# A transformer layer on eight cores: V by Strassen products on the odd cores, Wo's first block in halves, and the branch turned round

**Profile.** The page is one execution under the profiler, slowest core; times in us unless marked ns, Lnnn a source line. Parts: engine busy times, 40 slices in busy tenths (PEclk is TensorE's granted clock), DMA queues, the critical chain, the costliest instruction groups (busy, mean ns, idle before and its releaser), DMA issues.

```text
span 1606.1 us, 27890 instructions; the slowest of 8 cores (1591.0 to 1606.1 us)
## 1 busy us (share of the span) xinstructions
PE 1557.3 (97%) x10054; PEld 931.2 (58%) x10054; DVE 849.9 (53%) x1556; ACT 524.2 (33%) x827; POOL 128.5 (8%) x178
## 2 busy tenths in 40 slices
PE   4899999999978999999999999999999999999998
PEld 2555565555544445677777777777777544444443
DVE  4444454454534357577777777877777423212111
ACT  2544454454543103245454535354444000000000
POOL 0010010000000640000000000000000100000000
PEclk9999999999989999999999999999999999999999
DMA  9398597595796846344444444444443897656210
GB/s 236 83 147 133 107 152 129 88 153 105 118 121 115 178 88 210 97 86 70 77 77 73 78 80 80 80 80 80 80 80 66 162 208 154 144 100 159 59 53 28
DMA packets 136446, 177.15 MB, mean 110 GB/s; under 512 B 102000, under 2 KB 102000, under 8 KB 130288
## 3 DMA queue, kind: packets, MB, share of 16 engines
q0 software_dynamic: 24992, 112.73, 39.7%
q1 hardware_dynamic: 111312, 62.55, 18.5%
HBM read 236.06 MB, written 18.87 MB: 159 GB/s over the span
## 4 chain that ended last, share of the span: by engine, by line
PE 91%; DMA 5%; DVE 2%; SPq 1%; issue 0%; ACT 0%; DVEq 0%; ACTq 0%
PE PS L1469 36%; PE PS L1528 21%; PE PS L1300 21%; PE PS L1399 6%; DMA AR<-x 3%; PE PS L1373 2%; PE PS L1345 2%; DMA AR<-AR 2%; PE PS L1432 2%; SPq L610 1%; PE PS L1246 1%; PE PS L1319 1%; DVE BNS L798 0%; DVE AR L818 0%; DVE AR L1091 0%
## 5 line engine op out<-in xcount | busy, mean ns | idle before, releaser
L1469 PE MATMUL PS<-AR 128*128 128x384 bf16 (+1 forms) x4704 | 576.6, 286 | 0.7 <-DVE AR L1091 0.3
L1469 PEld LDWEIGHTS PS<-AR 128*128 128x128 bf16 x4704 | 424.1, 98 | 153.2 <-issue 1.2
L1300 PE MATMUL PS<-AR 128*128 128x384 bf16 (+1 forms) x2112 | 394.6, 344 | 13.4 <-DMA AR<-wkp 6.9
L1528 PE MATMUL PS<-AR 128*128 128x512 bf16 x1584 | 342.0, 379 | 0.0
L1300 PEld LDWEIGHTS PS<-AR 128*128 128x128 bf16 x2112 | 205.5, 99 | 177.4 <-issue 23.1
L1528 PEld LDWEIGHTS PS<-AR 128*128 128x128 bf16 x1584 | 154.9, 98 | 186.7
L1209 ACT ACTIVATE AR<-AR,SM 128x2048 bf16<-128x2048 bf16 x82 | 160.0, 2011 | 0.0
L1153 ACT ACTIVATE AR<-PS,SM 128x1152 bf16<-128x1152 f32 (+2 forms) x144 | 112.9, 791 | 141.0 <-DVE SM L833 124.5
L833 DVE TENSOR_REDUCE SM<-PS 128x1 f32<-128x1152 f32 (+2 forms) x144 | 109.5, 816 | 82.4 <-PE PS L1349 82.4
L1032 DVE TENSOR_TENSOR PS<-PS,AR 128x512 f32<-128x512 f32 x36 | 25.2, 699 | 240.6 <-PE PS L1528 240.5
L1214 ACT ACTIVATE AR<-PS 128x384 f32<-128x384 f32 x84 | 38.9, 489 | 319.0 <-PE PS L1469 176.9
(11 more groups left out here) (79 smaller groups left out, 1066.9 us busy)
## 6 DMA issues: line engine op xcount, KB each, us to landing
AR<-wgp POOLq DMA_DIRECT2D x44, 512.0 KB, 6.4
AR<-wup POOLq DMA_DIRECT2D x44, 512.0 KB, 6.3
AR<-wdp POOLq DMA_DIRECT2D x8, 1664.0 KB, 32.6
AR<-x SPq DMA_DIRECT2D x9, 1024.0 KB, 18.2
AR<-x POOLq DMA_DIRECT2D x9, 1024.0 KB, 8.0
x<-AR SPq DMA_DIRECT2D x9, 1024.0 KB, 4.5
AR<-x SPq DMA_DIRECT2D x36, 256.0 KB, 5.4
y<-AR SPq DMA_DIRECT2D x36, 256.0 KB, 3.5
```

What stands on the lines that cost most here:

```text
L1300: mm = t.matmul(out, lhs, rhs, start=(c == 0), stop=(c == NCH - 1))
L1469: mm = t.matmul(out, w[:, c * 128:(c + 1) * 128], h[:, c, ca:cb], start=(c == 0), stop=(c == 7))
L1528: mm = t.matmul(ring(j), m.a[k][:, tt * 128:(tt + 1) * 128], m.wd[dm % 2][p][:, (k - k0) * 512:(k - k0 + 1) * 512], start=(k == 0), stop=( ...
```

**Old kernel.**

| what | value |
|---|---|
| median of the runs | 1607.69 us |
| the profiled execution, its own time | 1607.64 us |
| its slowest span (core 4) | 1606.1 us |
| spans of cores 0 to 7 | 1596.7, 1600.3, 1591.4, 1598.0, 1606.1, 1602.5, 1591.0, 1598.0 us |
| TensorE busy, core 4 | 1557.3 us, 97% |
| VectorE, ScalarE, GpSimd busy, core 4 | 53%, 33%, 8% |
| core 4, 460 to 480 us: TensorE busy, clock, DMA share | 13.13 us, 0.76, 1.22 |
| core 4, 480 to 500 us: the same | 12.27 us, 0.82, 0.75 |
| core 5, 220 to 330 us: TensorE, VectorE, ScalarE, GpSimd busy | 110.00, 55.49, 47.62, 5.29 us |
| core 5, loads of Wv, issue to landing, least, median, most | 6.9, 13.5, 31.2 us |

**Computes.**

```python
S, D, H, HID = 2048, 2048, 16, 5632
n = layernorm(x)                                  # x is (4, S, D), float32
Q = (n @ Wq.T + bq) * 128 ** -0.25                # K in the same way
V = n @ Wv.T + bv
attn = softmax(where(causal, Q @ K.T, -inf))      # for each head
x = x + (attn @ V) @ Wo.T + bo
n = layernorm(x)
gate = silu(n @ ((wq_gate - 128) * s_gate[:, None]).T)
up = n @ ((wq_up - 128) * s_up[:, None]).T
x = x + (gate * up) @ ((wq_down - 128) * s_down[:, None]).T
```

**Modification.** On odd cores the second and third column blocks of V are made two token tiles at a time. The 2 x 2 blocks (two tiles by two halves of the 2048 inputs; two halves of the inputs by two halves of 256 columns) are multiplied with seven products of 8 matmuls of 256 columns, 56 in all, where 32 of 512 columns stood. They come in four units per pair: two products each in the first three, one in the last. GpSimd makes five sums of token blocks per pair; VectorE makes five sums of weight blocks per column block, two of them in place, in slots 2 to 4 of heads 0 and 4; ScalarE copies two products per pair to float32, and VectorE adds up the results with eight additions. Eight units go into each of heads 0 to 7. The last block's load moves from the end of head 8 to the end of head 7, and the load of bo from head 5 to head 8 on odd cores. On all cores the second half of Wo's first block is loaded one loop turn later, behind the Wk load of head 15. The branch tests for odd cores first, on every engine.

```diff
+        self.units = sorted(self.pj, key=self.pj.get)
+        self.npa = sum(f[0] != "s" for f in self.units)
+        self.pairs = [f for f in self.units if f[0] == "s" and f[2] % 4 == 0]
...
+        vs = []
+        for b in range(1, 3 if self.halves else 4):
+            if b in self.vpairs:
+                vs += [("s", b, i) for i in range(2 * self.nt)]
+            else:
+                vs += [("v", b, i) for i in range(self.nt)]
...
+         weigh=False, dmask=[1, 2, 3, 5, 6, 7, 9, 10, 11, 12],
+         vpairs=[]),
...
-         vshare=[4, 4, 4, 4, 3, 3, 3, 3, 4, 4, 4, 4, 4, 8, 8],
+         vshare=[8, 8, 8, 8, 8, 8, 8, 8, 4, 4, 4, 4, 5, 5, 6],
...
-         wv_at={(h, "end"): [(b, q) for q in range(4)] for h, b in ((-1, 1), (3, 2), (8, 3))}, weigh=True,
-         dmask=list(range(9))),
+         wv_at={(h, "end"): [(b, q) for q in range(4)] for h, b in ((-1, 1), (3, 2), (7, 3))}, weigh=True,
+         dmask=list(range(9)), vpairs=[1, 2]),
...
+        def pool_combine(g, r, m, n):
+
+            _, b, u = r.pairs[n]
+            i = u // 2
+            a11, a12, a21, a22 = (h_block(r, m, t, k) for t in (i, i + 1) for k in range(2))
+            if n == 0:
+                wait_ln(g, r, r.nt)
+            for x, (p, q, op, unit) in enumerate(((a11, a12, ALU.add, 0), (a21, a22, ALU.add, 1), (a11, a22, ALU.add, 2),
+                                                  (a21, a11, ALU.subtract, 2), (a12, a22, ALU.subtract, 3))):
+                if n:
+                    _, b0, u0 = r.pairs[n - 1]
+                    g.wait_ge(pj_mm, r.pj[("s", b0, u0 + unit)] + 1)
+                out = m.hc[x].rearrange("p (c t) -> p c t", c=8, t=128)
+                g.tensor_tensor(out, p, q, op).then_inc(hc_cb, 1)
...
+                if 2 * h < len(r.pairs):
+                    pool_combine(g, r, m, 2 * h)
                 g.wait_ge(pj_mm, r.pj[("k", h + 1, r.kp - 1)] + 1)
                 load_wk(g, m, h + 2)
+                if h == H - 3:
+                    load_wo(g, m, 0, (1,))
                 next_wv(g, r, m, h, "k")
                 g.wait_ge(pj_mm, r.q_last(h + 1) + 1)
                 load_wq(g, m, h + 2)
                 next_wv(g, r, m, h, "q")
+                if 2 * h < len(r.pairs):
+                    pool_combine(g, r, m, 2 * h + 1)
                 next_wv(g, r, m, h, "end")
-                if h == 5:
+                if h == (8 if r.vpairs else 5):
                     g.dma_start(out=m.bo, in_=bo_in.ap()).then_inc(c_bob, 16)
                 if h in EARLY[:r.early]:
                     load_early(g, r, m, EARLY.index(h))
                 if h == 12:
 
                     if not r.first:
-                        g.wait_ge(pj_mm, r.pj[("v", 3, r.nt - 1)] + 1)
+                        g.wait_ge(pj_mm, r.pj[r.v_end(3)] + 1)
                     g.wait_ge(av_mm, r.avn[(11, len(r.groups) - 1)] + 1)
-                    load_wo(g, m, 0)
+                    load_wo(g, m, 0, (0,))
...
+        def dve_wv_sum(v, m, b, x):
+
+            b11, b12, b21, b22 = (wv_block(m, k, n) for k in range(2) for n in range(2))
+            s1, s6, s7 = (w.rearrange("p (c j) -> p c j", c=8, j=256) for w in m.vw)
+            for q in range(4):
+                v.wait_ge(wvl[q], 16 * (b + 1))
+            if x in (1, 3):
+                v.wait_ge(vw_sm, 5 * (b - 1) + x)
+            out, p, q, op = ((s6, b11, b12, ALU.add), (b12, b12, b22, ALU.subtract), (s7, b21, b22, ALU.add),
+                             (b21, b21, b11, ALU.subtract), (s1, b11, b22, ALU.add))[x]
+            v.tensor_tensor(out, p, q, op).then_inc(vw_sm, 1)
+
+        def v_out(m, b, i, n):
+
+            return m.vt[b % 2][:, i * 512 + n * 256:i * 512 + (n + 1) * 256]
+
+        def dve_v_unit(v, r, m, f):
+
+            _, b, u = f
+            n, i, done = r.pair_of(f), u // 4 * 2, 8 * r.pair_of(f)
+            r1, r2 = m.vr
+
+            def half(unit, side):
+                x = bank(proj_bank(r, r.pj[("s", b, u // 4 * 4 + unit)]))
+                return x[:, side * 256:(side + 1) * 256]
+
+            v.wait_ge(pj_mm, r.pj[f] + 1)
+            if u % 4 == 0:
+                v.wait_ge(vm_cp, 2 * n + 1)
+                v.tensor_tensor(v_out(m, b, i, 1), r2, half(0, 1), ALU.add).then_inc(vm_ad, 1)
+            elif u % 4 == 1:
+                v.wait_ge(vm_cp, 2 * n + 2)
+                v.tensor_tensor(v_out(m, b, i + 1, 0), r1, half(1, 1), ALU.add).then_inc(vm_ad, 1)
+                v.wait_ge(vm_ad, done + 2)
+                v.tensor_tensor(r1, r1, half(0, 1), ALU.subtract).then_inc(vm_ad, 1)
+                v.tensor_tensor(r2, r2, half(1, 1), ALU.subtract).then_inc(vm_ad, 1)
+            elif u % 4 == 2:
+                v.wait_ge(vm_ad, done + 3)
+                v.tensor_tensor(r1, r1, half(2, 0), ALU.add).then_inc(vm_ad, 1)
+                v.wait_ge(vm_ad, done + 4)
+                v.tensor_tensor(r2, r2, half(2, 0), ALU.add).then_inc(vm_ad, 1)
+                v.wait_ge(vm_ad, done + 6)
+                v.tensor_tensor(v_out(m, b, i + 1, 1), r2, half(2, 1), ALU.add).then_inc(vm_ad, 1)
+            else:
+                v.wait_ge(vm_ad, done + 5)
+                v.tensor_tensor(v_out(m, b, i, 0), r1, half(3, 0), ALU.add).then_inc(vm_ad, 1)
...
-                    for kind, dm, tt in r.ends(k, part):
-                        if kind == "o":
-                            dve_o_part(v, r, m, dm, tt)
+                    for f in r.ends(k, part):
+                        if f[0] == "o":
+                            dve_o_part(v, r, m, f[1], f[2])
+                        elif f[0] == "s":
+                            dve_v_unit(v, r, m, f)
+                    for b in r.vpairs:
+                        at = {(2, 0): 0, (2, 1): 1, (3, 0): 2, (3, 1): 3, (4, 0): 4}
+                        if (k - 4 * (b - 1) * r.ns, part) in at:
+                            dve_wv_sum(v, m, b, at[(k - 4 * (b - 1) * r.ns, part)])
...
+        def act_v_unit(a, r, m, f):
+
+            n, unit = r.pair_of(f), f[2] % 4
+            a.wait_ge(pj_mm, r.pj[f] + 1)
+            if n:
+                a.wait_ge(vm_ad, 8 * n)
+            a.activation(m.vr[1 - unit], bank(proj_bank(r, r.pj[f]))[:, 0:256], AF.Identity).then_inc(vm_cp, 1)
+
         def act_proj(a, r, m, f):
             kind, h, part = f
+            if kind == "s":
+                if part % 4 < 2:
+                    act_v_unit(a, r, m, f)
+                return
...
+        def wait_copied(t, r, f):
+
+            if f[0] == "s":
+                t.wait_ge(vm_ad, 8 * r.pair_of(f) + (3, 4, 7, 8)[f[2] % 4])
+            else:
+                t.wait_ge(pj_ev, r.copied(f))
+
+        def pe_v_piece(t, r, m, f, piece):
+
+            _, b, u = f
+            n, unit, i = r.pj[f], u % 4, u // 4 * 2
+            if piece == 0:
+                wait_copied(t, r, r.units[n - 3])
+                t.wait_ge(vw_sm, 5 * (b - 1) + (2, 4, 5, 5)[unit])
+                t.wait_ge(hc_cb, 5 * r.pair_of(f) + (1, 2, 4, 5)[unit])
+            s1, s6, s7 = (w.rearrange("p (c j) -> p c j", c=8, j=256) for w in m.vw)
+            d12, d21 = wv_block(m, 0, 1), wv_block(m, 1, 0)
+            hs5, hs2, hs1, hs6, hs7 = (x.rearrange("p (c t) -> p c t", c=8, t=128) for x in m.hc)
+            products = (((h_block(r, m, i, 0), d12), (hs5, wv_block(m, 1, 1))),
+                        ((h_block(r, m, i + 1, 1), d21), (hs2, wv_block(m, 0, 0))),
+                        ((hs1, s1), (hs6, s6)),
+                        ((hs7, s7),))[unit]
+            total = 8 * len(products)
+            for q in range(total * piece // r.cut, total * (piece + 1) // r.cut):
+                lhs, rhs = products[q // 8]
+                c = q % 8
+                out = bank(proj_bank(r, n))[:, q // 8 * 256:(q // 8 + 1) * 256]
+                mm = t.matmul(out, lhs[:, c, :], rhs[:, c, :], start=(c == 0), stop=(c == 7))
+            if piece == r.cut - 1:
+                mm.then_inc(pj_mm, 1)
...
         def pe_program(t):
-            with t.If(t.partition_id() % 2 == 0):
+            with t.If(t.partition_id() % 2 == 1):
+                pe_share(t, ROLES[1], last)
+            with t.Else():
                 pe_share(t, ROLES[0], first)
-            with t.Else():
-                pe_share(t, ROLES[1], last)
```

More of the change, by code:

```diff
@@ L54 @@
     dmask: list
+    vpairs: list
     def __post_init__(self):
@@ L110, in __post_init__, with copied, pair_of, v_end @@
         self.oseq += [(3, tt, 0) for tt in range(self.no)]
+    def copied(self, f):
+        return sum(x[0] != "s" for x in self.units[:self.pj[f] + 1])
+    def pair_of(self, f):
+        return self.pairs.index((f[0], f[1], f[2] // 4 * 4))
+    def v_end(self, b):
+        return ("s", b, 2 * self.nt - 1) if b in self.vpairs else ("v", b, self.nt - 1)
     def width(self, j):
@@ L131, in q_of @@
         last = (max(tiles) * 128 + 127) // self.qw
-        return max(self.pj[("q", h, p)] for p in range(first, last + 1))
+        return [("q", h, p) for p in range(first, last + 1)]
```

(81 more changed lines are left out.)

**Effect.** New time over old: 1.055, so slower.

The kernel became slower: median 1696.24 us (1693.07 to 1716.95, 6 runs) against 1607.84 us (1603.05 to 1612.83, 6 runs), a ratio of 1.055 with a 95% interval of 1.0522 to 1.0577. The profiled execution took 1697.36 us.

A forecast was written before the change was run, and what follows sets the result against it. The slower of even and odd cores sets the end. Even core 4 reaches about 1595; odd cores go 1602.5 minus 13.9, plus 5 to 7 given back, near 1595; with 1.5 to the run's time, about 1597 us, range 1587 to 1609.

The forecast's parts named there:

- 5 to 7 us given back: Odd cores: VectorE's extra additions before row maxima and its wait for Wv were to return 5 to 7 us of the saving.
- the little room in softmax: Odd cores' attention: softmax was said to have little room, as TensorE already waits 9.5 us for exponentials.
- the wait for Wv: VectorE in slot 2 of heads 0 and 4 waits for all four Wv quarters, landing after median 13.5, up to 31.2 us.
- GpSimd's sums fit beside this: Odd cores: GpSimd's sums were to fit beside the other work, each half-pair being made one pair ahead; no cost given.
- The rival of the forecast: VectorE and GpSimd hold up softmax in every slot of heads 0 to 7, over 20 us, odd cores 1615; slower had 0.09.
- The saving of 13.9 us of TensorE time: Odd cores' V: each tile pair falls from 7.27 to 6.40 us; 16 pairs save 13.9 us, 1602.5 to 1588.6.
- The step on the even cores: Wo's second half behind head 15's Wk removes much of 14.6 us waiting and later clock loss; core 4 to about 1595.
- the halves and the branch: Wo's first block split around head 15's Wk, to help even cores; turned branch on all cores under 2 us either way.

**Why the prediction was wrong.**

The forecast was 1597 us with 1587 to 1609 us as range, and 0.77 for faster. The time was 1696.24 us.

- **The main cause.** In heads 0 to 7 of the odd cores softmax runs as a chain from slot to slot (scores, VectorE's row maximum, ScalarE's exponential, the next scores), and VectorE works strictly in its order. The change put two delays into that order. GpSimd's sums of token blocks block VectorE's scaling of the probabilities: one took 7.46 us where it takes 0.75 us, until the last sum of a burst was over. And VectorE's additions wait for copies that ScalarE makes only after its exponential, 2.00 us idle in one slot of core 3; over the 16 pairs VectorE stood idle for 31.1 us before the addition behind the second copy, on each odd core. Heads 0 to 7 grew from 333.5 to 419.9 us, by 86.4 us, against 88.4 us that the run lost. With GpSimd's sums after the first pair cut to an eighth they took 401.6 us, with the copies moved from ScalarE to VectorE 395.7 us, with both 365.7 us: 54.2 of the 86.4 us, of which 11.7 us show only when both are taken away.
- **"5 to 7 us given back" was the step that failed.** It was the forecast's term for what the odd cores lose. It was set from eight more additions per pair, the little room in softmax, and the wait for Wv. That something is given back was right and the size off by a factor of over 12: 86.4 us in place of 5 to 7. (Heads 0 to 7 hold as many matmul columns as before, so the 86.4 us have no saving in them.) Additions of 0.41 us each were weighed as busy time; what counted was where in VectorE's order they stand and what they wait for. Narrowing six of VectorE's ten operations per pair to 16 of 256 columns, once the delays were out, gave only 7.8 us. The wait for all four quarters of Wv, whose loads take up to 31.2 us, was not seen: VectorE had no idle time before its ten sums of weight blocks on cores 1, 3 and 5.
- **"GpSimd's sums fit beside this" failed.** As time of GpSimd they do fit: it was busy 183 of 419 us. But they are not free for VectorE, whose scalings grew from 78.7 to 109.1 us on one core. The Trainium skill's page "SBUF — State Buffer", section "Who interferes with whom", lists `tensor_scalar`, the form used for the scaling, among those that can take the ports shared with GpSimd. The trace agrees that such a scaling is held up beside GpSimd's sums, 7.46 us against 0.75 us. The rival of the forecast, GpSimd and VectorE holding up softmax in every slot with over 20 us given back, was named with 1615 us; it was the right mechanism in part and far too small. It was not in every slot: on core 1, 18 of the 56 scalings of heads 0 to 7 took over 1.3 times the shortest of their form. The delay by ScalarE's copies was not in it.
- **The saving of 13.9 us of TensorE time.** A 256-column product did cost 0.113 to 0.115 us in dense stretches (28 in 3.22 us with the change, 40 in 4.53 us with both delays out and the bank freed early), as the forecast had it with 0.114 us. In heads 0 to 7 there was nothing to save, as they took 4 tiles of V over from head 8, and TensorE stopped being the limit there: it was idle for 61 of 419 us on core 1. The saving lay in heads 8 to 14, where TensorE's busy time fell by 10 to 12 us; of this 6.1, 1.8 and 2.3 us came out on cores 1, 5 and 7 and nothing on core 3.
- **The step on the even cores held; the halves and the branch were not free for the odd ones.** In the profiled runs core 4 went from 1606.1 to 1594.9 us, its 6.9 us wait for Wk vanished and the one for transposed probabilities fell from 7.7 to 4.3 us; the forecast was about 1595 us. One pair of profiles would be weak evidence, as core 4 ended at 1583.7 to 1613.2 us in other runs of the kernel before. But with V in plain tiles again and the rest of the change kept, the slowest even core had a median of 1588.6 us over 10 runs against 1600.6 us over 12. The run's time is the maximum of both kinds, so this gain did not count. The same runs had the slowest odd core at 1610.5 us against 1604.1 us. The forecast had taken the branch as under 2 us either way and the halves of Wo's block at nothing for odd cores; together they cost some 6 us, and the run took 1612.01 us, ratio 1.0031 (0.9999 to 1.0063), not the 1597 us of the forecast even without its Strassen units.
- **The wait named in the profile was mostly a symptom.** TensorE's largest new wait was for a PSUM bank (a part of the memory that its products go to, which VectorE's additions set free), 49 us in 16 waits. With one of the banks freed early and all else kept, this wait fell to 29.4 us on core 3, but heads 0 to 7 still took 416.2 us, 3.7 us less, and the runs 1696.24 and 1683.53 us: the wait for exponentials grew from 18.5 to 31.5 us. With the two delays gone the same edit gave 6.8 us. No run took the bank wait away as a whole.
- **What stays open.** 32.2 us remain in heads 0 to 7 with both delays out, 6.8 us of them the bank and 7.8 us the length of six operations; 17.6 us were not taken apart, except that the first pair's whole sums were still in head 0, and that most of them lie in heads 0 and 4, where VectorE sums the weight blocks. The clock is part of the loss as the profile shows it: on core 1 the same matmul columns of heads 0 to 7 kept TensorE busy for 330.9 us before and 358.3 us after, at a granted clock of 1.00 and 0.93, and for 338.4 us at 0.99 with both delays out. So 20 of these 27 us went with the delays; what the clock costs by itself was not measured.

**What to carry to other kernels.**

When an engine that stands in a chain from slot to slot is given more work, do not count the busy time: ask what each new operation waits for, and whether anything delays the ones behind it in that engine's order. Work given to an idle engine is not free if it holds up instructions of one on the chain; here 0.75 us became 7.46 us. And take the longest wait in the profile as a place to start, not as the cause: taking 20 of its 49 us away alone gave 3.7 us, removing the two delays ahead of it gave 54.2 us.

**What the runs showed of the hardware that was not expected.**

One VectorE scaling in bfloat16 was held through several GpSimd instructions: it began at 123.97 us, in a burst of five sums of about 2.1 us, and ended 0.57 us after the last of them, not after the one under way, though three of the five began after it. GpSimd's times in this profile are rough. VectorE's row maxima, which read PSUM, kept their 1891 ns mean (211.8 us in sum, before and after).

Two delays in one chain were worth more together than apart: 54.2 us against 18.3 and 24.2 us.
